# Keys and values rotated on GpSimd in natural layout, with a reordered opening and the values' weight products moved to the last eight steps

**Profiler page.** One profiled execution on the slowest core, in us unless ns is written; L12 is line 12 of the kernel. 1 busy time (PEld: TensorE's weight loads), 2 busy tenths in 40 slices (PEclk: granted clock), 3 DMA queues, 4 the chain that ended last, 5 costly groups with the idle time before them and its releaser, 6 DMA issues.

```text
span 183.2 us, 4653 instructions
## 1 busy us (share of the span) xinstructions
PE 168.4 (92%) x1768; PEld 147.8 (81%) x1768; DVE 136.4 (74%) x313; ACT 124.9 (68%) x241; POOL 79.0 (43%) x50
## 2 busy tenths in 40 slices
PE   0889995999999999999999999988999999999993
PEld 0667864898898988988988889877768999999992
DVE  3766876878787788778877878777765487777863
ACT  3358886787888788888888788879798633333410
POOL 0062001766545664566446654675466411111220
PEclk9999999999999999999999999999999999999999
DMA  5995322424433432541542421312210001000003
GB/s 158 342 263 188 86 47 51 116 77 115 109 103 90 122 94 65 124 134 30 147 106 83 115 54 36 101 35 48 52 63 4 0 0 32 29 31 30 2 0 115
DMA packets 10133, 15.56 MB, mean 85 GB/s; under 512 B 1536, under 2 KB 4864, under 8 KB 10112
## 3 DMA queue, kind: packets, MB, share of 16 engines
q1 hardware_dynamic: 10112, 15.28, 30.0%
HBM read 9.96 MB, written 1.05 MB: 60 GB/s over the span
## 4 chain that ended last, share of the span: by engine, by line
PE 72%; DVE 15%; DMA 6%; ACT 3%; issue 2%; SPq 0%; DVEq 0%
PE ps_t L721 20%; PE ps_a L721 20%; PE ps_c L721 15%; PE ps_s L721 9%; DVE mx L560 8%; DMA f1w<-w_f_dram 6%; DVE q_hl L553 5%; PE ps_s L809 3%; PE ps_t L835 2%; PE ps_s L835 2%; PE ps_t L970 1%; DVE y L700 1%; ACT L435 1%; ACT p_f L398 1%; ACT xn L380 1%
## 5 line engine op out<-in xcount | busy, mean ns | idle before, releaser
L321 POOL TENSOR_TENSOR p_lo<-p_f,p_hi 128x1024 f16<-128x1024 f32 x32 | 68.5, 2141 | 51.9 <-ACT p_hi L418 44.7
L560 DVE TENSOR_REDUCE mx<-ps_s 128x2 f32<-128x512 f32 x64 | 44.0, 691 | 15.4 <-PE ps_s L721 14.4
L398 ACT ACTIVATE p_f<-ps_t 128x1024 f32<-128x1024 f32 x32 | 32.7, 1022 | 11.1 <-PE ps_t L721 11.1
L418 ACT ACTIVATE p_hi<-ps_t 128x1024 f16<-128x1024 f32 x32 | 32.8, 1024 | 0.0
L356 ACT ACTIVATE q_hl<-ps_a 64x256 fp32r<-64x256 f32 x64 | 24.2, 379 | 8.6 <-PE ps_a L721 8.3
L553 DVE TENSOR_TENSOR q_hl<-ps_a,q_hl 64x256 fp32r<-64x256 f32 x64 | 27.0, 422 | 3.2 <-ACT q_hl L356 1.7
L721 PEld LDWEIGHTS ps_c<-v_hi,p_hi 128*128 128x128 f16 x256 | 23.7, 98 | 6.2 <-issue 3.7
L721 PE MATMUL ps_c<-v_hi,p_hi 128*128 128x65 f16 x256 | 26.9, 196 | 0.1
L721 PE MATMUL ps_c<-v_lo,p_hi 128*128 128x64 f16 x256 | 26.7, 193 | 0.0
L721 PE MATMUL ps_c<-v_hi,p_lo 128*128 128x65 f16 x256 | 26.7, 193 | 0.0
L721 PE MATMUL ps_s<-k_hi,q_hl 128*128 128x256 f32 x128 | 25.5, 283 | 0.3 <-DVE m_lo L506 0.3
(11 more groups left out here) (121 smaller groups left out, 361.0 us busy)
## 6 DMA issues: line engine op xcount, KB each, us to landing
q_hm<-q_hl SPq DMA_DIRECT2D x32, 128.0 KB, 2.3
wo<-w_o_dram SPq DMA_DIRECT2D x8, 320.0 KB, 2.9
f1w<-w_f_dram SPq DMA_DIRECT2D x8, 288.0 KB, 3.0
wq<-w_q_dram SPq DMA_DIRECT2D x8, 256.0 KB, 2.8
out_dram<-y SPq DMA_DIRECT2D x8, 128.0 KB, 1.8
kvr<-kv_rope_dram SPq DMA_DIRECT2D x1, 640.0 KB, 6.2
x_sb<-x_rows_dram SPq DMA_DIRECT2D x2, 256.0 KB, 3.7
wkr<-w_kr_dram SPq DMA_DIRECT2D x8, 64.0 KB, 2.1
```

What stands on the lines that cost most here:

```text
L321: nc.gpsimd.tensor_tensor(p_lo[:, b].rearrange("p j h s -> p (j h s)"), p_f32[:, b % 2, :], p_hi[:, b].rearrange("p j h s -> p (j h s)"), ...
L398: nc.scalar.activation(p_f32[:, b % 2, :], scores_t, ACT.Exp)
L418: nc.scalar.activation(p_hi[:, b].rearrange("p j h s -> p (j h s)"), scores_t, ACT.Exp).then_inc(phi_set, 1)
L560: nc.vector.tensor_reduce(mx[:, b, 2 * h:2 * h + 2], ps_s[:, h, :].rearrange("p (c l) -> p c l", c=SC), AX_X, ALU.max).then_inc(max_set, 1)
```

**Starting point.**

| what | before |
| --- | --- |
| time, median of 3 runs (lowest to highest) | 185.67 us (185.6 to 185.92) |
| the profiled execution's own time | 185.07 us |
| its span | 183.2 us |
| TensorE matmul busy | 168.4 us, 92% |
| VectorE busy | 136.4 us, 74% |
| ScalarE busy | 124.9 us, 68% |
| GpSimd busy | 79.0 us, 43% |
| granted TensorE clock | full in every slice |
| loads: kvr, wo, f1w, wq, each issue | 640, 320, 288, 256 KB |

**Computes.**

```python
# x: 4 x 256 rows of 256; ctx_512 (kv_c): 4 x 256 rows of 64; 16 heads, K = 128, D_C = 64, D_CQ = 192, R = 64
def xattn(hidden_q, kv_c, Wq, w_kc_q, w_kc_kv, W_qr, W_kr, Wo):
    q_hk = (hidden_q @ Wq.T).reshape(b, s, H, K)
    q_big = jnp.einsum('bshk,hkq->bshq', q_hk, w_kc_q)
    kv_rope = kv_c * cos[None] + _rotate_half(kv_c) * sin[None]
    q_r = jnp.einsum('bshq,hqr->bhsr', q_big, W_qr)
    k_r = jnp.einsum('bld,hdr->bhlr', kv_rope, W_kr)
    scores = jnp.einsum('bhsr,bhlr->bhsl', q_r, k_r)
    attn = jax.nn.softmax(scores, axis=-1)
    ctx_c = jnp.einsum('bhsl,bld->bhsd', attn, kv_rope)
    ctx_lat = jnp.einsum('bhsd,hkd->bshk', ctx_c, w_kc_kv)
    return ctx_lat.reshape(b, s, H * K) @ Wo.T

x = x + tanh(g_xattn) * xattn(layernorm(x), ctx_512, ...)
x = x + tanh(g_ffn) * (layernorm(x) @ (weight * scale_weight[:, None]).T + bias)
```

**Modification.** Keys and values: x's context is now loaded in natural layout (rows on partitions, 768 columns with the tables of cos and sin, 384 KB where 640 KB were loaded). GpSimd multiplies by cos and by the crossed sin and adds, writing every row twice (kr). TensorE transposes kr for the keys; values are read from kr itself, so the sums on TensorE fall away. The normalisation of x's last four tiles goes from ScalarE to GpSimd. Loads, folds and queries of the opening are put in another order; wo, ffn_raw and rowo are loaded later. In the steps the eight products fold_n move to steps 24 to 31, one each (before: one in the first step of each pair p >= 1, and the last in step 30), wo gets two buffers, and fold_1 is made one head in step b = 0 and one in b = 1.

```diff
         def n_of(p, b):
+            n = 4 * p + b - (STEPS - NP)
+            return n if n >= 0 else None
-        LN_GROUPS = (range(0, 2), range(2, 4), range(4, NT))
+        LN_GROUPS = (range(0, 2), range(2, 4), range(4, 6), range(6, NT))
...
+            load(f1w[:], w_f1[0], f1w_in)
             load(x_sb[:, 0:2, :], x[:, 0:2, :], x_in[0])
-            load(f1w[:], w_f1[0], f1w_in)
+            load(ident_sb[:], identity, ident_in)
+            load(wq[:], w_q[0], wq_in)
             load(x_sb[:, 2:4, :], x[:, 2:4, :], x_in[1])
-            load(wq[:], w_q[0], wq_in)
-            load(idents[:], identities, ident_in)
             load(wkr[:], w_kr[0], wkr_in)
-            load(kvr[:], kv_rope, kvr_in)
+            load(kvp[:], kv_tables, kvp_in)
             load(x_sb[:, 4:, :], x[:, 4:, :], x_in[2])
-            load(gate[:], gates.partition_broadcast(P), gate_in)
-            load(wo[:], w_o[0], wo_in)
...
+            def rotate(b, e):
...
+                nc.gpsimd.tensor_tensor(whole, kv, cos, ALU.mult)
+                nc.gpsimd.tensor_tensor(crossed[:, :, :, lo], kv[:, :, :, hi], sin[:, :, :, lo], ALU.mult)
+                nc.gpsimd.tensor_tensor(crossed[:, :, :, hi], kv[:, :, :, lo], sin[:, :, :, hi],
+                                        ALU.mult).then_inc(krm_set, 1)
+            def rotated(b, e, nth):
+                gp.wait_ge(krm_set, nth)
...
+                nc.gpsimd.tensor_tensor(kr[:, tiles], kr_cos[:, tiles].unsqueeze(2).broadcast_to(shape),
+                                        kr_sin[:, tiles].unsqueeze(2).broadcast_to(shape),
+                                        ALU.add).then_inc(kr_set, e - b)
...
+            gp.wait_ge(kvp_in, 16)
+            rotate(0, 1)
+            rotated(0, 1, 1)
+            rotate(1, 2)
+            rotated(1, 2, 2)
+            rotate(2, 4)
+            rotated(2, 4, 3)
+            normalise(2)
+            normalise(3)
...
# TensorE, the opening
-            fold_1(0)
+            fold_1(0, ps_w(0, 1))
+            fold_2(0)
             pe.wait_ge(ident_in, 16)
             turn_rows(0)
-            fold_2(0)
+            fold_3(0)
             turn_rows(1)
-            fold_3(0)
             keys(0)
-            queries(0, 0)
+            queries_1(0)
+            fold_1(1, ps_w(1, 1))
             keys(1)
-            fold_1(1)
-            pe.wait_ge(klo_set, 1)
-            scores(0, 0, 0)
-            pe.wait_ge(g_set, 2)
-            scores(0, 0, 1)
-            queries(0, 1)
...
-            pe.wait_ge(turned_set, B)
-            sum_values(range(0, NT // 2))
+            scores_1(0)
+            queries_1(1)
+            fold_2(1)
             turn_rows(2)
-            pe.wait_ge(max_set, 2)
-            fold_2(1)
             turn_maxima(0, 0)
-            sum_values(range(NT // 2, NT)).then_inc(v_done, 1)
-            pe.wait_ge(klo_set, 2)
-            scores(0, 1, 0)
-            pe.wait_ge(mtsb_set, 2)
-            scores(0, 1, 1)
-            pe.wait_ge(xtlo_set, 3)
-            queries(0, 2)
+            fold_3(1)
+            scores_1(1)
+            keys(2)
+            queries_1(2)
+            pe.wait_ge(mlo_set, 2)
             turn_rows(3)
-            keys(2)
+            keys(3)
...
# TensorE, the fold of a step
-                    elif b == 0:
                         wait(pe, phi_set, g)
-                        fold_n(p - 1)
-                    elif is_at_most(p, NP - 3):
-                        wait(pe, phi_set, g)
-                        (None, fold_1, fold_2, fold_3)[b](p + 2)
-                    elif p == NP - 1 and b == 2:
-                        wait(pe, phi_set, g)
-                        fold_n(p)
+                        if n_of(p, b) is not None:
+                            fold_n(n_of(p, b))
+                        elif g == 1:
+                            fold_1(2, ps_i(g))
+                        elif b < 2:
+                            fold_1(p + 2, ps_i(g), (b,))
+                        elif b == 2:
+                            fold_2(p + 2)
+                        else:
+                            fold_3(p + 2)
...
             pe.wait_ge(phi_set, STEPS - 1)
+            pe.wait_ge(nlo_set, NP)
             turn_context(1)
```

More of the change, by code:

```diff
@@ L45, with flamingo_kernel @@
 TINY = 1e-20
-def flamingo_kernel(nc, x, kv_rope, identities, w_f1, w_q, w_kr, w_o,
+def flamingo_kernel(nc, x, kv_tables, identity, w_f1, w_q, w_kr, w_o,
                     w_ffn, rows_o, gates, out):
@@ L133, in flamingo_kernel, with ps_b, ps_k @@
         ps_f = ps_s[:, 1, :]
-        ident, ident4 = idents[:, 0, :], idents[:, 1, :]
+        ident = ident_sb[:]
+        def ps_b(b):
+            return ps_t[:, b // 2, b % 2, :]
+        def ps_k(b):
+            return (ps_c[:, 0:S] if b else ps_s[:, 0, 0:S])
         def ps_i(g):
@@ L165, in flamingo_kernel @@
         x_in = [sem(f"x_in{i}") for i in range(3)]
-        kvr_in, ident_in, gate_in = sem("kvr_in"), sem("ident_in"), sem("gate_in")
-        f1w_in, wq_in, wkr_in, wo_in = sem("f1w_in"), sem("wq_in"), sem("wkr_in"), sem("wo_in")
+        kvp_in, ident_in, gate_in = sem("kvp_in"), sem("ident_in"), sem("gate_in")
+        f1w_in, wq_in, wkr_in = sem("f1w_in"), sem("wq_in"), sem("wkr_in")
+        wo_in = [sem(f"wo_in{i}") for i in range(2)]
         ffn_in, small_in = sem("ffn_in"), sem("small_in")
@@ L261, in reload @@
                 load(buf, src, landed)
-            reload(f1w[:], w_f1[1], f1_done, 1, f1w_in)
+            reload(f1w[:], w_f1[1], f1_done, 2, f1w_in)
             reload(wq[:], w_q[1], f2_done, 1, wq_in)
             reload(wkr[:], w_kr[1], f3_done, 1, wkr_in)
+            load(gate[:], gates.partition_broadcast(P), gate_in)
+            copy_queries(0, 0)
+            reload(f1w[:], w_f1[2], f1_done, 4, f1w_in)
+            copy_queries(0, 1)
+            reload(wq[:], w_q[2], f2_done, 2, wq_in)
+            put_maxima(0, 0)
+            copy_queries(0, 2)
+            load(wo[:, 0], w_o[0], wo_in[0])
+            load(wo[:, 1], w_o[1], wo_in[1])
             load(ffn_raw[:], w_ffn, ffn_in)
             load(rowo[:], rows_o.partition_broadcast(P), small_in)
[L269 to L274, removed]
             def step(p):
@@ L284, in step @@
                         reload(wkr[:], w_kr[p + 2], f3_done, p + 2, wkr_in)
-                    if b == 0 and p >= 1:
-                        reload(wo[:], w_o[p], nf_done, p, wo_in)
+                    n = n_of(p, b)
+                    if n is not None and n + 2 < NP:
+                        reload(wo[:, n % 2], w_o[n + 2], nf_done, n + 1, wo_in[n % 2])
                     if b == 1 and is_at_most(p, NP - 4):
-                        reload(f1w[:], w_f1[p + 3], f1_done, p + 3, f1w_in)
+                        reload(f1w[:], w_f1[p + 3], f1_done, 2 * (p + 3), f1w_in)
                     if b == 2 and is_at_most(p, NP - 4):
@@ L457, in step @@
                         queries_high(p + (b + 3) // B, (b + 3) % B)
-                    if opening:
-                        exps(0, 0)
-                    if opening:
+                    if b == 1 and p == 0:
                         act.wait_ge(vinv_set, 1)
-                        nc.scalar.activation(v_hi[:, :, 0:DC], ps_c[:].rearrange("p (t d) -> p t d", t=NT),
-                                             ACT.Copy, scale=vscale[:, 0:1]).then_inc(vhi_set, 1)
+                        nc.scalar.activation(v_hi[:, :, 0:DC], kr[:, :, 0, :], ACT.Copy,
+                                             scale=vscale[:, 0:1]).then_inc(vhi_set, 1)
+                        act.wait_ge(gate_in, 16)
+                        nc.scalar.activation(tanhs[:], gate[:], ACT.Tanh).then_inc(tanh_set, 1)
                     if isinstance(p, int) and p == NP - 1 and b == B - 1:
                         context_high(0)
-                    if not opening:
-                        exps(p, b)
+                    exps(p, b)
                     if isinstance(p, int) and p == NP - 2 and b == 2:
@@ L529, in moments, with deviate, normalise @@
                 ins.then_inc(var_set, 1)
-            def normalise(i):
+            def deviate(i):
                 v.wait_ge(std_set, i + 1)
                 group = slice(LN_GROUPS[i].start, LN_GROUPS[i].stop)
-                link(nc.vector.reciprocal(rstd[:, group], std[:, group]))
+                return nc.vector.reciprocal(rstd[:, group], std[:, group])
+            def normalise(i):
+                link(deviate(i))
                 for t in LN_GROUPS[i]:
@@ L547, in keys_low @@
                 rows = slice(b * S, (b + 1) * S)
-                split_low(k_lo[0:DC, rows], ps_b(b)[0:DC, 0:S], k_hi[0:DC, rows].bitcast(F32), klo_set)
+                split_low(k_lo[0:DC, rows], ps_k(b)[0:DC], k_hi[0:DC, rows].bitcast(F32), klo_set)
             def queries_low(p, b):
@@ L593, in _ @@
             queries_low(0, 0)
[L594 to L598, removed]
+            deviate(2).then_inc(rstd_set, 1)
+            moments(3)
+            maxima(0, 0, 1, 0)
```

(96 more changed lines are left out.)

165 lines of the change are left out of this document (88 added, 77 removed).

**Estimate beforehand.** Bounds: transfers (second f1w) first in the opening, then the vector engine and TensorE handing over work; in steps, the vector engine's maxima. 185.67 - 3.0 - 1.0 + 1.5 = 183.2 us, 8 times in 10 between 180.8 and 185.6.

**Effect.** Change in run time: +2.3%.

| | before | after |
| --- | --- | --- |
| median of the timed runs | 185.77 us (185.6 to 185.92, 4 runs) | 191.68 us (189.2 to 196.49, 4 runs) |
| the profiled execution: time, span | 185.07, 183.2 us | 196.49, 194.7 us |
| mean granted TensorE clock of the profiled execution | 1.000 | 0.952 |

The ratio is 1.0229 (95% interval 1.018 to 1.0278). It leaves out the executions in which the clock was lowest; the median of all would give 1.032, and the clock is a part of the story, so the medians are given as well.

A forecast was written before the change was run, and what follows sets the result against it.

The forecast's parts named there:

- 3.0 us gained in the opening: Ahead of the ordinary steps: smaller transfers, no value sums and normalisation moved to GpSimd gain 3.0 us.
- 1.0 gained in the steps: Steps with the first fold: splitting it brings 3.85 us to 3.65, 0.2 us for each of five pairs, 1.0 in all.
- 1.5 lost at the end: Last eight steps: five more products, with little room in the last pair, lose 1.5 us.
- The second f1w arrives 2 to 2.7 us earlier: Opening: with 640 KB out of the load queue, the weight TensorE waits for until 14.01 us comes 2 to 2.7 us earlier.
- removing the sums of the values gives TensorE's time back: Opening: the change removes the sums of the values on TensorE, two groups of 0.84 us.
- GpSimd stood idle: Opening: GpSimd, being idle, can take the second normalisation and eight more small operations on natural keys; no separate size.
- the rival: GpSimd late, TensorE stalls in strict order, opening gains nothing, last pair loses 2 us: 186.6 us; slower was given 0.10.

The follow-up runs named there:

- the three repairs: The changed kernel with the last four tiles normalised on the vector engine, vmax taken early and the values' scale computed behind step 2's maxima; median 192.22 us.

**Why the prediction was wrong.**

The prediction was 183.2 us: 3.0 us gained in the opening, 1.0 gained in the steps, 1.5 lost at the end. The measured median was 191.68 us, 5.9 us more than before.

**The main cause** is the new opening. TensorE has less to do there, but it waits for longer at round trips through ScalarE and VectorE and for GpSimd's late results, so that the ordinary steps begin later: the fifth one (step 4) at 40.5 to 46.8 us in the eight other kernels with the new opening, where the kernel before has 39.61. In and behind those waits the granted clock also falls from 2.4 to 1.2 GHz in many executions. In the profiled execution of the changed kernel TensorE was busy for 3.84 of the 6 us ahead of 26 us (5.86 before); there the clock fell for the first time. It then waited 2.60 us for the maxima ahead of step 1, and 2.98 us ahead of step 3. In that wait, near 43 us, the clock fell again; step 3 ran at half clock and took 6.24 us (43.61 to 49.85), where a step takes 3.7, and step 4 began 10.2 us late. Six executions ranged from 189.2 us at a mean clock of 0.991 to 196.49 at 0.952. The best evidence that the waits bring the clock down is a kernel whose opening had been partly repaired and still took 192.22 us in the median (187.75 to 194.02), with three of five executions at a clock under 0.97. With 42 matmuls added that nobody reads, put into TensorE's waits, it took 188.57 us (187.68 to 189.81), and all six executions kept a clock of 0.991 or more. These are few executions on two chips, and the kernel before fell to 0.955 to 0.960 as well in 3 of 40 executions, so this link is supported and not proven. The Trainium skill, page "TensorE: Matmul & The Clock Gate", section "A second HAM failure mode: psum-queue depth-cycling", tells of a kernel in which short idle times between groups of matmuls make the clock swing between its two levels. The traces here agree in kind, with longer idle times, such as the 2.98 us in which the clock fell near 43 us.

**"The second f1w arrives 2 to 2.7 us earlier" did not carry the sum.** The fold that needs it began at 13.1 us without waiting, and at 12.4 in the kernel with the values' hold taken out, where it had waited until 14.05. But with the old opening, and only the folds moved, it also began at 12.6 us without waiting, so the 14.05 us of one trace was partly chance and no run shows that the smaller transfers gained 2 us. And the next thing on the path was the load of the keys (5.79 us from issue, landed at 9.4) and four GpSimd operations of 1.84 us in all for the first batch, up to 11.3 us, which TensorE took in order ahead of the first queries.

**The gain of 3.0 us in the opening is the term that failed, and first in it "removing the sums of the values gives TensorE's time back".** The prediction read two groups of 0.84 us in the chain of waits. The trace has two groups, but only the second is in the chain:

```profile
15.49 1.28 ACT L435
...
16.99 0.99 ACT xn L380 x2
...
19.25 0.84 PE ps_c L721 x8
```

TensorE made the first from 16.57 to 17.57 us, while the chain was with ScalarE until 17.98. So that one could give nothing back. Before, TensorE was busy for 16.75 of the 20 us from 12 to 32; with v_lo's hold taken out of the changed kernel and the recorded clock full until 31 us, for 11.21 us. Part of the difference is work that now comes behind 32 us (76 matmuls on record against 111), but none of it became an earlier step: step 0 began 2.5 us later in the changed kernel, not earlier, and step 1 3.1 us later. No kernel with the sums put back was run.

**"GpSimd stood idle" overlooked its start-ups.** Its all-reduce of the values' maximum starts 5.5 to 6.2 us behind the last operation ahead of it when its input is ready in time, and the next subtraction about 7 us behind that. With the maximum ready at 20.4 us, the all-reduce still started at 30.4, 6.08 us behind the second normalisation. The two normalisations (2.47 and 2.43 us, 1.23 a tile, where the vector engine needs 0.37) moved the all-reduce from 23.65 to 29.27 us and the first subtraction from 31.26 to 36.63. This was the danger named in the prediction, GpSimd late and TensorE stalled in its strict order, with 186.6 us as its time. The real one was dearer: the rival let the opening gain nothing, while it lost time, and the clock was not in it. The Trainium skill, page "GPSIMD Engine Reference", section "2.1 Instruction dispatch", states about 6 us for the first call of a freshly loaded GpSimd function, with nothing in the profile to see; the 5.96 us of idle "issue" (time for which the profile shows no cause) ahead of the all-reduce agrees in length, and so does 6.21 in the kernel before.

**Not foreseen: the values' low part held by GpSimd.** The vector engine's operation for it (v_lo) used to read PSUM and now reads two SBUF operands. It took 2.72 us and the small product behind it 2.08, against 0.74 and 0.62 in the kernel before, where a subtraction of GpSimd was in work as well. When GpSimd's first subtraction was made to wait for them, they took 0.74 and 0.15 us, step 4 began 6.2 us earlier (43.66 against 49.85), and the kernel took 189.98 us. By ratio to the kernel before this is 1.016 against 1.023, with intervals that overlap, so what the hold costs in the typical run is near 1 us and not settled. The Trainium skill, page "SBUF — State Buffer", section "Who interferes with whom", says that a vector instruction with two SBUF inputs contends with a GpSimd instruction that reads SBUF; by that rule this is what the trace shows, also for the product of 128 x 1 elements, which ended with the subtraction.

**The steps and the end were right in direction and near in size.** From step 4 to step 24 the kernel took 73.53 us (49.85 to 123.38) against 74.15: 0.6 us gained, 1.0 forecast. From step 24 to the end it took 71.32 us against 69.44: 1.9 us lost, 1.5 forecast. With the folds alone moved in the kernel before, the time rose by 0.6% (0.2 to 1.0), 1.1 us. In all ten kernels with the moved folds, the time from step 4 to the end is 144.8 to 145.0 us, against 143.6 before, whatever their opening.

So of 5.9 us some 1.3 are the folds and some 4.6 lie ahead of step 4. How these divide between half clock and plain delay was not measured in the changed kernel itself. In the partly repaired one the added matmuls took away 3.6 us of the median; in the changed one the best execution, at a clock of 0.991, was still 3.4 us above the median before, folds included. With GpSimd's chain early and step 0 in another order, the best execution had step 4 begin 0.9 us late and took 187.11 us; the median of four was 189.05. How much of the rest belongs to the rotation of the keys on GpSimd and how much to the order of the opening stays open; no kernel with the old keys and the new order was run.

**What to carry to other kernels.**

Work taken from TensorE is a gain only where TensorE is what the others wait for; where it fills a round trip, its removal opens a hole, and in this kernel the clock often fell to half near such holes and made the next steps dear. Before a job is given to an engine that "stands idle", look at what it must do next and at the idle "issue" time ahead of that, for the job shifts all of it. Where executions of one kernel differ by several per cent, read their granted clocks beside their times before looking for other causes.

**What the runs showed of the hardware.**

- The granted clock can fall more than once in an opening, at other places in each execution: near 26.0 us and 43.0 us in the changed kernel, near 13.8 us with the maximum taken early, near 15.2 us with the three repairs, near 31.0 us with the hold taken out.
- A matmul of 256 columns took 0.28 us at the full clock and 0.41 at half. From 12.0 to 17.6 us the changed kernel's matmuls took 0.41 us while the row of the granted clock read 1.00, so ahead of the first recorded change the row is not to be trusted and the durations are. The execution of 187.11 us shows it too: mean clock 1.000, and 0.41 us for these matmuls from 12.1 to 17.7 us. In the kernel before they took 0.28 us from 12.3 us on. The rows, first in the changed kernel, then in that of 187.11 us, then in the kernel before:

```profile
12.05 0.41 PE L758 MATMUL ps_a<-xt_lo,m_hi 128*128 128x256 f32 x1
...
17.31 0.41 PE L758 MATMUL ps_a<-xt_hi,m_lo 128*128 128x256 f32 x1
...
12.27 0.28 PE L721 MATMUL ps_a<-xt_lo,m_hi 128*128 128x256 f32 x1
```

- GpSimd has a second start-up that had not been expected: 6.9 to 7.2 us of "issue" between the all-reduce and the next subtraction with its input ready, in the kernel before as well (7.24), and 8.05 in the kernel with the rows normalised on the vector engine.
- A vector instruction on 128 x 1 elements took 2.08 us beside a GpSimd subtraction and 0.15 us without it. It was so in two other kernels as well (2.09 and 2.11 us), while the larger operation ahead of it, which began before the subtraction there, took its usual 0.74 us.
